# Delta x of the even half-steps, transposed on TensorE and split into limbs there, in a three-layer selective scan

**Trace summary.** How to read it: one execution, slowest core, us unless ns; L and a number is a source line. 1 busy time by engine, 2 the same in 40 slices (tenths; PEclk the granted TensorE clock), 3 DMA queues, 4 the chain that set the end, 5 groups by cost and what they waited for, 6 DMA issues and landing times. The chain is left out here.

```text
span 9540.0 us, 165389 instructions
## 1 busy us (share of the span) xinstructions
PE 8207.5 (86%) x49258; PEld 3889.4 (41%) x49258; DVE 5882.0 (62%) x6688; ACT 4777.5 (50%) x10731; POOL 6198.1 (65%) x2676
## 2 busy tenths in 40 slices
PE   6888888888888888888888888888888888878989
PEld 3333333334433333434334344444343434335655
DVE  4666666666666666666666666666666666654348
ACT  4555555555555555555555555555555555533332
POOL 5777777777777777777777777777777777750000
PEclk8888877877788888878888888888888888875559
DMA  3222222222222222222232222222222222220000
GB/s 76 40 41 41 39 41 40 39 41 41 39 42 40 43 41 41 40 42 40 43 58 50 50 51 51 51 51 53 50 52 57 51 52 49 51 53 6 0 0 14
DMA packets 1650303, 405.56 MB, mean 43 GB/s; under 512 B 1497713, under 2 KB 1585364, under 8 KB 1648741
## 3 DMA queue, kind: packets, MB, share of 16 engines
q1 hardware_dynamic: 1649509, 395.03, 22.8%
HBM read 273.29 MB, written 121.48 MB: 41 GB/s over the span
## 5 line engine op out<-in xcount | busy, mean ns | idle before, releaser
L327 POOL TENSOR_TENSOR h<-h 128x1024 f32<-128x1024 f32 x2624 | 6144.6, 2364 | 2299.2 <-DVE h L377 1737.7
L479 ACT ACTIVATE h<-psD 128x480 f32<-128x480 f32 (+1 forms) x6312 | 3487.1, 592 | 3619.3 <-PE psD L566 3539.3
L377 DVE TENSOR_TENSOR h<-h,psX 128x1024 f32<-128x1024 f32 x2630 | 3212.1, 1221 | 1698.9 <-PE psX L509 1106.6
L566 PE MATMUL psD<-row,al 128*128 128x160 bf16 x16832 | 2234.4, 262 | 1035.8 <-ACT h L479 604.8
L509 PE MATMUL psX<-um 128*128 128x256 bf16 x5260 | 2653.5, 639 | 15.6 <-DVE h L377 15.6
L566 PEld LDWEIGHTS psD<-row,al 128*128 128x128 bf16 x16832 | 1504.7, 111 | 2273.9 <-issue 1108.5
L373 DVE TENSOR_TENSOR psX<-psX,bt 128x1024 f32<-128x1024 f32 x1315 | 1617.9, 1230 | 900.7 <-PE psX L512 900.0
L578 PE MATMUL psC<-h,cz 128*32 128x320 f32 x16832 | 1873.0, 523 | 4.5 <-DVE h L377 2.8
L509 PEld LDWEIGHTS psX<-um 128*128 128x128 bf16 x5260 | 665.0, 151 | 1480.0 <-issue 1337.0
L512 PE MATMUL psX<-rdx,sel 128*128 128x256 bf16 x5260 | 1000.6, 321 | 87.5 <-issue 71.3
L512 PEld LDWEIGHTS psX<-rdx,sel 128*128 128x128 bf16 x5260 | 478.4, 108 | 1041.4 <-issue 738.6
(11 more groups left out here) (127 smaller groups left out, 3996.4 us busy)
## 6 DMA issues: line engine op xcount, KB each, us to landing
row<-ud SPq DMA_DIRECT2D x789, 120.0 KB
um<-ub SPq DMA_DIRECT2D x526, 90.0 KB
um<-ub SPq DMA_DIRECT2D x2104, 22.5 KB
ud<-d SPq DMA_DIRECT2D x526, 60.0 KB, 1.9
ub<-d SPq DMA_DIRECT2D x526, 60.0 KB, 6.2
y<-ysb SPq DMA_DIRECT2D x1315, 16.0 KB, 2.5
yld<-y SPq DMA_DIRECT2D x450, 40.0 KB
ux<-d SPq DMA_DIRECT2D x263, 60.0 KB, 6.3
```

What stands on the lines that cost most here:

```text
L327: nc.gpsimd.tensor_tensor(now, now, before, ALU.mult).then_inc(S["s_u"], 1)
L377: nc.vector.tensor_tensor(now, now, new, ALU.add).then_inc(S["s_h"], 1)
L479: nc.scalar.activation(hb[ke][:, :, :, :, e0:e0 + ne].rearrange("p a t x e -> p (a t x) e"), psD[i % 2][:, 0:ne * COLS].rearrange("p (e c) ...
L566: last = nc.tensor.matmul(psD[i % 2][:, v * COLS:(v + 1) * COLS], al[:, 16 * q + j + v, :], row[k][:, j + v, :], start=True, stop=True)
```

**Timings so far.**

| what | value |
|---|---|
| time, median of 3 runs (range) | 9563.89 us (9563.76 to 9585.46) |
| profiled execution: its own time | 9541.82 us |
| profiled execution: span | 9540.0 us |
| PE busy in the span | 8207.5 us (86%) |
| POOL busy | 6198.1 us (65%) |
| DVE busy | 5882.0 us (62%) |
| ACT busy | 4777.5 us (50%) |
| DMA bytes moved, mean rate | 405.56 MB, 43 GB/s |

**Reference program.**

```python
def _ssm_layer(x, A_log, Dp, W_dbc, W_dt, b_dt):      # x: 64 sequences x 750 (375, 187) steps x 64 channels
    A = -exp(A_log)
    delta, Bm, Cm = split(einsum('ble,ce->blc', x, W_dbc), [1, 65], axis=-1)
    delta = softplus(einsum('blr,er->ble', delta, W_dt) + b_dt)
    dA = exp(delta[..., None] * A)
    dBx = (delta * x)[..., None] * Bm[:, :, None, :]
    hs = scan(h[t] = dA[t] * h[t-1] + dBx[t])          # h: 64 channels x 64 states for each sequence
    return einsum('blen,bln->ble', hs, Cm) + Dp * x
# three such layers, each on the mean of pairs of steps of the one before;
# then a GRU and an expert layer, which the change doesn't touch
```

**Patch.** Delta x of the first 80 columns (the f = 0 half-steps) is now written to `zt`, transposed on PE (group 8) into `psS`, and split into limbs there as 80 x 128 values (`u3`), so that each limb operation becomes two smaller ones: 128 x 320 in `d3` and 80 x 128 in `u3`. It is stored with 64 channels adjacent (`uad`), and the moving operand of the products with B, now `ua`, is read with the 64 channels adjacent; before, `um` was read 2 bytes out of every 40. B stays as it was, in `ub`. One of the two stores to `ub` with 40-byte pieces, which stood ahead of the loads of `row`, is gone, and the store of `uad` stands behind them. The first limb copy moves from group 8 to group 9, the third limb from slot 6 to slot 5. The two B matmuls' results lie elsewhere in `psS`, and the weights of a layer are loaded ahead of each layer.

```diff
 C_STEP, Z_STEP, TR_STEP = 0, 2, 23
-CZ_STEP, ZA_STEP, ZL_STEP, P0_STEP, P1_STEP = 1, 3, 4, 8, 12
+CZ_STEP, ZA_STEP, ZL_STEP, DT_STEP, P0_STEP, P1_STEP = 1, 3, 4, 8, 9, 12
 DX_STEPS = (0, 2, 5, 7, 10, 12, 15, 17, 20)
 Y_STEPS = (1, 4, 6, 9, 11, 14, 16, 19)
 EV_STEPS = (5, 10, 15, 21)
-DL_SLOT, R1_SLOT, P2_SLOT = 2, 4, 6
...
-        um = [sb(f"um{k}", [128, 6, HALF, T * 4], BF16) for k in range(2)]
+        ua = [sb(f"ua{k}", [128, 4, T * 4, HALF], BF16) for k in range(2)]
+        ub = [sb(f"ub{k}", [128, 2, HALF, T * 4], BF16) for k in range(2)]
...
-        d3 = sb("d3", [128, 5, 3, T * 16], BF16)
+        d3 = sb("d3", [128, 4, 3, T * 16], BF16)
+
+        u3 = sb("u3", [T * 16, 2, 3, HALF], BF16)
...
-        zone, done, bone = slice(0, COLS), slice(COLS, 2 * COLS), slice(2 * COLS, 3 * COLS)
-        both, limbed, b_one = slice(0, 2 * COLS), slice(0, 5 * COLS // 2), slice(5 * COLS // 2, 3 * COLS)
-        ub = nc.dram_tensor("ub", [2, 2, 3, 4, 128, T * 4], BF16, kind="Internal").ap()
+        zone, dx_one, b_all = slice(0, COLS), slice(COLS, 3 * COLS // 2), slice(3 * COLS // 2, 5 * COLS // 2)
+        both, limbed, b_one, turned_dx = slice(0, 2 * COLS), slice(0, 2 * COLS), slice(2 * COLS, 5 * COLS // 2), slice(2 * COLS, 2 * COLS + 128)
+        at0, at1 = slice(0, T * 16), slice(T * 16, COLS)
+        ubd = nc.dram_tensor("ubd", [2, 3, 4, 128, T * 4], BF16, kind="Internal").ap()
+        uad = nc.dram_tensor("uad", [2, 2, 3, 4, T * 4, HALF], BF16, kind="Internal").ap()
         ux = nc.dram_tensor("ux", [2, 3, 128, T * 16], BF16, kind="Internal").ap()
...
                 sp.wait_ge(S["s_p2"], c + 1)
                 for f in range(2):
                     sp.dma_start(ud[k, :, :, 80 * f:80 * f + 80].rearrange("j n x -> n j x"), d3[:, f, :, :]).then_inc(S["s_ud"], 16)
-                for v in range(2):
-                    sp.dma_start(ub[k, v].rearrange("l x n g -> n (l x) g"), d3[:, 2 + 2 * v].rearrange("p l (x g) -> p (l x) g", x=4)).then_inc(S["s_us"], 16)
-                sp.dma_start(ux[k].rearrange("l n x -> n l x"), d3[:, 3]).then_inc(S["s_ux"], 16)
+                sp.dma_start(ubd[k].rearrange("l x n g -> n (l x) g"), d3[:, 3].rearrange("p l (x g) -> p (l x) g", x=4)).then_inc(S["s_us"], 16)
+                sp.dma_start(ux[k].rearrange("l n x -> n l x"), d3[:, 2]).then_inc(S["s_ux"], 16)
                 sp.wait_ge(S["s_ud"], there)
                 for j in range(3):
                     src = ud[k, j].rearrange("(g e) x -> g (e x)", e=16).unsqueeze(0).broadcast_to([3, 8, 16 * COLS])
                     sp.dma_start(row[k][24 * j:24 * j + 24, :, :], src).then_inc(s_row[k], 16)
+                sp.wait_ge(S["s_q2"], c + 1)
+                sp.dma_start(uad[k].rearrange("b l x g e -> (x g) (b l) e"), u3[:].rearrange("r b l e -> r (b l) e")).then_inc(S["s_ua"], 16)
 
             def limbs_in(c, c0):
 
-                k, there, free, loaded = c0 % 2, snap(sp, c * 32 + 32), snap(sp, c * SLOTS - SLOTS), snap(sp, c * 16 + 16)
+                k, free, there = c0 % 2, snap(sp, c * SLOTS - SLOTS), snap(sp, c * 16 + 16)
+                wait(sp, S["s_dxb"], free, (c0 - 1) * SLOTS)
                 sp.wait_ge(S["s_us"], there)
-                wait(sp, S["s_dxb"], free, (c0 - 1) * SLOTS)
                 for b in range(2):
-                    src = ub[k, 1].rearrange("l x (b n) g -> b (l x) (n g)", b=2)[b].unsqueeze(0).broadcast_to([3, 12, HALF * T * 4])
-                    sp.dma_start(um[k][b:72:2, 4 + b, :, :], src).then_inc(s_um[k], 16)
+                    src = ubd[k].rearrange("l x (b n) g -> b (l x) (n g)", b=2)[b].unsqueeze(0).broadcast_to([3, 12, HALF * T * 4])
+                    sp.dma_start(ub[k][b:72:2, b, :, :], src).then_inc(s_um[k], 16)
+                sp.wait_ge(S["s_ua"], there)
                 for x in range(4):
                     for b in range(2):
-                        src = ub[k, 0, :, x].rearrange("l (b n) g -> b l (n g)", b=2)[b].unsqueeze(1).broadcast_to([3, 3, HALF * T * 4])
-                        sp.dma_start(um[k][2 * x + b:72:8, x, :, :], src).then_inc(s_um[k], 16)
-                sp.wait_ge(S["s_ux"], loaded)
+                        src = uad[k, b, :, x].rearrange("l g e -> l (g e)").unsqueeze(1).broadcast_to([3, 3, HALF * T * 4])
+                        sp.dma_start(ua[k][2 * x + b:72:8, x, :, :], src).then_inc(s_um[k], 16)
+                sp.wait_ge(S["s_ux"], there)
                 sp.dma_start(rdx[k][0:24, :, :], ux[k].rearrange("l (r e) x -> (l r) (e x)", e=16)).then_inc(s_rdx[k], 16)
...
 
+            def turned(j):
+                return u3[:, :, j, :]
+
+            def turned_values():
+                return psS[0:T * 16, turned_dx].rearrange("r (b e) -> r b e", b=2)
+
             def values():
-                return psS[:, limbed].rearrange("p (q x) -> p q x", q=5)
+                return psS[:, limbed].rearrange("p (q x) -> p q x", q=4)
...
                         nc.vector.tensor_tensor(psS[:, zone], psS[:, zone], rz[:], ALU.add).then_inc(S["s_dl"], 1)
                         dve.wait_ge(S["s_dl"], c + 1)
-                        nc.vector.tensor_tensor(psS[:, done], psS[:, zone], xin[kx][:], ALU.mult).then_inc(S["s_dd"], 1)
+                        nc.vector.tensor_tensor(zt[:, at0], psS[:, at0], xin[kx][:, at0], ALU.mult).then_inc(S["s_dd"], 1)
+                        nc.vector.tensor_tensor(psS[:, dx_one], psS[:, at1], xin[kx][:, at1], ALU.mult).then_inc(S["s_dd"], 1)
                     if s == R1_SLOT:
                         dve.wait_ge(S["s_p0"], c + 1)
+                        dve.wait_ge(S["s_q0"], c + 1)
                         nc.vector.tensor_tensor(values(), values(), limb(0), ALU.subtract).then_inc(S["s_r1"], 1)
+                        nc.vector.tensor_tensor(turned_values(), turned_values(), turned(0), ALU.subtract).then_inc(S["s_r1"], 1)
                     if s == P2_SLOT:
                         dve.wait_ge(S["s_p1"], c + 1)
+                        dve.wait_ge(S["s_q1"], c + 1)
                         nc.vector.tensor_tensor(limb(2), values(), limb(1), ALU.subtract).then_inc(S["s_p2"], 1)
+                        nc.vector.tensor_tensor(turned(2), turned_values(), turned(1), ALU.subtract).then_inc(S["s_q2"], 1)
...
-                limbs = psS[:, limbed].rearrange("p (q x) -> p q x", q=5)
+                limbs = psS[:, limbed].rearrange("p (q x) -> p q x", q=4)
+                dx_limbs = psS[0:T * 16, turned_dx].rearrange("r (b e) -> r b e", b=2)
...
 
-                        act.wait_ge(S["s_dd"], c + 1)
+                        act.wait_ge(S["s_dt"], c + 1)
                         if c0 > 0:
                             act.wait_ge(s_row[(c0 - 1) % 2], halves(c - 1, c0 - 1) * ROWS)
-                            act.wait_ge(S["s_us"], c * 32)
+                            act.wait_ge(S["s_us"], c * 16)
                             act.wait_ge(S["s_ud"], c * 32)
                             act.wait_ge(S["s_ux"], c * 16)
+                            act.wait_ge(S["s_ua"], c * 16)
                         nc.scalar.activation(d3[:, :, 0, :], limbs, ACT.Copy).then_inc(S["s_p0"], 1)
+                        nc.scalar.activation(u3[:, :, 0, :], dx_limbs, ACT.Copy).then_inc(S["s_q0"], 1)
                     if i == P1_STEP and l2 is not None:
-                        act.wait_ge(S["s_r1"], c + 1)
+                        act.wait_ge(S["s_r1"], c * 2 + 2)
                         nc.scalar.activation(d3[:, :, 1, :], limbs, ACT.Copy).then_inc(S["s_p1"], 1)
+                        nc.scalar.activation(u3[:, :, 1, :], dx_limbs, ACT.Copy).then_inc(S["s_q1"], 1)
...
-                        last = nc.tensor.matmul(out, um[k][:, 4:6, :, g].rearrange("p b n -> p (b n)"), um[k][:, 0:4, :, g], start=True, stop=True)
+                        last = nc.tensor.matmul(out, ub[k][:, :, :, g].rearrange("p b n -> p (b n)"), ua[k][:, :, g, :], start=True, stop=True)
...
-                        nc.tensor.matmul(psS[:, zone], wbd[:, 3 * (l2 % 2), :], xin[kx][:], start=True, stop=True)
-                        nc.tensor.matmul(psS[:, bone], wbd[:, 3 * (l2 % 2) + 1, :], xin[kx][:], start=True, stop=True).then_inc(S["s_zb"], 1)
+                        nc.tensor.matmul(psS[:, zone], wbd[:, Z, :], xin[kx][:], start=True, stop=True)
+                        nc.tensor.matmul(psS[:, b_all], wbd[:, B_, :], xin[kx][:], start=True, stop=True).then_inc(S["s_zb"], 1)
+                    if i == DT_STEP and l2 is not None:
+                        pe.wait_ge(S["s_dd"], c * 2 + 2)
+                        nc.tensor.transpose(psS[0:T * 16, turned_dx], zt[:, at0], ident[:]).then_inc(S["s_dt"], 1)
```

More of the change, by code:

```diff
@@ L32 @@
 EV_STEPS = (5, 10, 15, 21)
-DL_SLOT, R1_SLOT, P2_SLOT = 2, 4, 6
+DL_SLOT, R1_SLOT, P2_SLOT = 2, 4, 5
 def layer_of(g):
@@ L79, in ssm @@
         xq = sb("xq", [128, COLS])
-        wbd = sb("wbd", [128, 6, 128])
+        wbd = sb("wbd", [128, 4, 128])
         at = yld[:].rearrange("r i f -> r (i f)")[0:HALF, 0:3 * HALF]
@@ L86, in ssm @@
```

(49 more changed lines are left out.)

**Predicted.** The loop through DRAM and `row`, and POOL's waits, set the 31.8 us period; 6.2 us less nears POOL's 23.6 us floor. 263 periods give 1630 us, taken as 1590 for mutual waiting: 7970 us, between 7550 and 8500.

**After the run.** Change in run time: -15.5%.

| | before | after |
|---|---|---|
| time, median of 8 runs (range) | 9569.25 us (9539.63 to 9585.46) | 8078.94 us (8072.99 to 8088.78) |
| span of the profiled execution | 9540.0 us | 8078.7 us |
| ratio, 95% interval | | 0.8445 (0.8435 to 0.8456) |

What follows compares the result with a forecast made beforehand.

Steps and rivals of the forecast that it cites:

- The size of the products' gain: PE's f = 0 products: with adjacent channels, 504 ns each falls to the f = 1 matmuls' 191 ns, 6.3 us less per period.
- How much of it reaches the end: Of the 6.3 us PE saves per period, about 4.2 us lie between the arrival of `row` and the third limb.
- One store fewer: One small-piece store (6.2 us to landing) no longer stands ahead of the `row` loads: about 1.5 us per period.
- The third limb one slot earlier: The limb moves one slot up: about 1.7 us less per period.
- The transpose and the doubled limb operations: On the path between `row` and the third limb, they add about 1.2 us per period.
- Adding the gains: Savings of 4.2, 1.5 and 1.7 us less 1.2 us added sum to 6.2 us, a period of 25.6 us.
- GpSimd as the new bound: POOL's ten operations of 2.364 us make a floor of 23.6 us per period; POOL takes over as the bound.

**Why the prediction was right.**

The forecast was 7970 us, in a range that holds the measured 8079 us. The 1490 us have two causes. The main one is that the products of f = 0 read adjacent elements: with the strided read put back, the changed kernel took 9139 us, 1060 us more, and with the adjacent read alone the kernel before took 8975 us, 592 us less. The rest, one store of 40-byte pieces fewer ahead of the loads of `row` and the other limb places, is worth 428 us with the strided read and 878 us with the adjacent one. On the average of both orders that is 826 us for the read and 653 us for the rest.

- **The size of the products' gain: right.** The prediction took the f = 1 matmuls (191 ns) as the price of an adjacent read of the same size. The product went from 504 to 182 ns; 20 in a period are 6.4 us, forecast 6.3. With the adjacent read alone it is 182 ns as well, so nothing else in the change did it. The Trainium skill, on the page "SBUF — State Buffer", section "Door 1: The DMA port swizzle", says of SBUF that successive accesses in one 16-byte line go at full bandwidth, that it takes two or more in a line, and that each step to a new line costs; it gives no price. The trace agrees: one element out of every 40 bytes took 504 ns a product, adjacent ones 182, and the f = 1 matmuls, which read 8 bytes out of every 40, stood at 191 ns before.
- **How much of it reaches the end: right in place, too high alone.** The prediction put 4.2 us of it between the arrival of `row` and the third limb; in its own period of the timeline three groups of four products lie on that way, which is 3.8 us. With the rest of the change in place the read is worth 1060/263 = 4.03 us a period. Alone it shortened that way by 2.90 us (18.98 to 16.08), and the time by 592/263 = 2.25 us a period; the rest became waiting for `row`, 5.30 us a period where it was 1.34.
- **One store fewer: right.** Forecast 1.5 us a period; with it put back the changed kernel took 332 us more, 1.26 us a period.
- **The third limb one slot earlier: right.** Forecast 1.7 us; with the limb back in slot 6 it was 513 us more, 1.95 us a period. The first limb copy one group later, which belongs to the same change, was not run by itself.
- **The transpose and the doubled limb operations: wrong.** Forecast 1.2 us more in a period. With everything but these and their store the kernel took 8096 us against 8079 us: no cost. The transpose runs 0.27 us on a PE that has idle time. The two third-limb operations together take longer than the one that they replace (484 and 277 ns on DVE, for 568), but the stores that `row` is loaded from wait for the first of them alone, and it is the shorter by 84 ns. Why nothing shows is argued; that they cost nothing is measured.
- **Adding the gains: wrong.** The prediction summed 4.2, 1.7 and 1.5 us as if each had its own worth. Each taken out of the changed kernel by itself, they are worth 4.03, 1.95 and 1.26 us, 7.24 us in all, but together they brought 5.67 us. They hang together: with the read strided `row` is never late, so a shorter way to `row` brings 428 us and no more; with `row` late, a faster PE waits longer. That overlap of about 1.6 us, which the prediction put at nothing, and the 1.2 us of the transpose, which did not come, nearly cancel. So the time was hit closer, 109 us off, than the sum deserved; that part is luck.
- **GpSimd as the new bound: wrong.** The prediction took 23.6 us of GpSimd work as the floor and expected to end on it. The period is 26.48 us, and GpSimd idles 737 of 6000 us. The loop from the third limb through DRAM to `row` and back sets the period: PE waited for `row` in 218 of some 225 periods. A delay of 1.28 us between third limb and `row`, from the second store, lengthened the period by 1.23 us, and moving the third limb one slot later, which delayed it by 1.78 us behind `row`, lengthened it by 2.04 us. A kernel bound by GpSimd would have hidden part of that; here GpSimd's waits for VectorE grew with it, from 3.0 to 4.9 us a period.

The steps in the order in which they were tried are 2.25 us for the read, 3.34 us (878/263) for store and limb places, and 0.07 us for the transposition: 5.66 us of the 5.67 measured, against 6.2 forecast.

What sets the 14.42 us from `row` to the third limb after the change is open in part. In its first 5.3 us ScalarE waits for TensorE. From there to the first limb copy ScalarE's list has one idle time of 0.44 us, and VectorE, from delta's addition on, works without a pause to the third limb; the two come together at the first limb's remainder within 0.10 us. Putting delta's addition and its products one slot later on VectorE left the period at 26.51 us. That doesn't clear VectorE's order: the 1.97 us a period that it had waited for ScalarE's logarithm became 1.95 us of waiting for TensorE's products. It does show that the first limb copy doesn't wait for delta, since delta came 2.0 us later and the copy at 10.99 us after `row` as against 10.94. That points to ScalarE's own list; no run took work off it.

**What to carry to other kernels.**

Where a loop goes out through DRAM and back, count in how many periods the engine waits for the DMA, and put a known delay into each half: if the period grows by it, the loop is the bound. That the halves add up to the period shows nothing, since they do so for any event that comes once a period. A saving counts only as far as it lies on the loop, and what an engine saves elsewhere shows up as a longer wait for the same DMA. When a wait is to be filled by moving work ahead, look where the wait went before the run is read: here the idle time moved to another wait, of the same length. Two reliefs of two bounds that lie close together were worth more together than apart here (592 and 428 us alone, 1490 us together), so neither is judged by its run alone. Before a matmul is taken as costing what its shape says, compare its busy time with that of another of the same shape: 504 against 191 ns was in the trace of the kernel before, and the difference was the layout of the moving operand.

**What the runs showed of the hardware.**

The strided read does not follow TensorE's clock. In the kernel before, four products took 2.02 us in a stretch whose granted clock is 0.50 (1.2 GHz) and again 2.02 us in one at 1.00 (2.4 GHz); so did, on the mean, the 152 groups of four that lay wholly at 0.50 between 1000 and 7000 us, and the 661 at 1.00. The first two rows are of the timeline, the next two of the windows view.

```profile
3018.06 2.02 PE L509 MATMUL psX<-um 128*128 128x256 bf16 x4
...
3025.23 2.02 PE L509 MATMUL psX<-um 128*128 128x256 bf16 x4
```

```profile
3018.06:3020.05 1.99, 1.99 (x10) 0.78 (x7) 0.00 (x0) 0.00 (x0) 1.99 (x2) 0.50 0.15 34
3025.23:3027.20 1.97, 1.97 (x10) 0.73 (x7) 1.39 (x2) 0.45 (x1) 0.46 (x1) 1.00 0.15 43
```

The adjacent read does follow it: in the changed kernel 1.07 us at 0.50 and 0.66 us at 1.00 (on the mean of the same stretch 1.07 and 0.65 us).

```profile
3014.46 1.07 PE L538 MATMUL psX<-ua,ub 128*128 128x256 bf16 x4
...
3020.60 0.66 PE L538 MATMUL psX<-ua,ub 128*128 128x256 bf16 x4
```

```profile
3014.46:3015.50 1.04, 1.04 (x10) 0.86 (x7) 0.00 (x0) 0.00 (x0) 1.04 (x2) 0.50 0.17 51
3020.60:3021.20 0.60, 0.60 (x10) 0.59 (x7) 0.57 (x2) 0.46 (x1) 0.00 (x0) 1.00 0.08 30
```

The weights of the same products are still read one element out of 20, and a load of them takes 152 ns where one of adjacent elements takes 97 (mean ns behind the busy time, 1000 to 7000 us): 55 ns more for 128 columns, where the stride cost the moving operand 322 ns more for 256.

```profile
L538 PEld LDWEIGHTS psX<-ua,ub 128*128 128x128 bf16 x4508 | 509.5, 152 | 602.9 <-issue 414.8 <-DVE h L396 166.8
L541 PEld LDWEIGHTS psX<-rdx,sel 128*128 128x128 bf16 x4508 | 350.4, 97 | 907.8 <-issue 734.6 <-DVE h L396 129.0
```

The granted clock falls about once a period, around the arrival of `row`. In the changed kernel PE was busy 1.77 us of the 5.5 us ahead of that arrival, had 0.50 in the 5 us behind it, and 0.99 after that:

```profile
3006.00:3011.50 5.50, 1.77 (x12) 0.97 (x12) 4.08 (x5) 1.58 (x5) 5.18 (x3) 0.86 0.28 87
3011.70:3016.70 5.00, 4.99 (x27) 3.43 (x28) 3.28 (x3) 2.38 (x5) 5.00 (x3) 0.50 0.13 36
3016.70:3021.70 5.00, 4.44 (x45) 2.38 (x43) 2.77 (x6) 4.21 (x11) 2.74 (x2) 0.99 0.15 53
```

What that costs can be read: eight float32 matmuls of line 610 took 1.30 us at 0.50, and 0.75 us later in the period, on the very way from `row` to the third limb.

```profile
3013.23 1.30 PE L610 MATMUL psC<-h,cz 128*32 128x320 f32 x8
...
3017.36 0.75 PE L610 MATMUL psC<-h,cz 128*32 128x320 f32 x8
```

That the wait for `row` brings the fall about is not shown. With the strided read put back PE never waits for `row`, and the clock falls all the same; there it was 0.86 on the mean of 1000 to 7000 us, against 0.88 in the changed kernel:

```profile
3018.00:3020.00 2.00, 2.00 (x8) 0.82 (x6) 0.54 (x1) 0.16 (x1) 1.67 (x1) 0.79 0.21 63
3020.00:3022.00 2.00, 2.00 (x14) 1.52 (x16) 1.22 (x2) 1.08 (x3) 2.00 (x2) 0.50 0.11 25
```
